# A conditioned transformer block: a new order of GpSimd, SP and VectorE near the end of the attention loop, the MLP code written into the branches, modulation products on two column tiles

## The chip, the cores and the metric

One core of a Trainium2 chip. It has five engines that run their own instruction streams and wait for each other on semaphores: TensorE (PE, matrix products into PSUM), VectorE (DVE), ScalarE (ACT), GpSimd (POOL), and SyncE (SP), which here only issues DMAs. The metric is the time of one execution in microseconds on the device; what counts is the median of several.

## The reference

A block with attention and an MLP; both results are layer-normalised, modulated by rows computed from a condition vector, gated and added to the residual.

```python
ada = silu(c @ ada1_w + ada1_b) @ ada2_w + ada2_b                  # (2, 6*256)
shift_msa, scale_msa, gate_msa, shift_mlp, scale_mlp, gate_mlp = split(ada, 6)
attn = attention(x, mask, 16 heads of 16) @ proj_w + proj_b        # x: (2, 1024, 256)
x = x + gate_msa * (layernorm(attn) * (1 + scale_msa) + shift_msa)
mlp = gelu(x @ fc1_w + fc1_b) @ fc2_w + fc2_b                      # 256 -> 1024 -> 256
x = x + gate_mlp * (layernorm(mlp) * (1 + scale_mlp) + shift_mlp)
```

In this reference the mask given to the block is true for the last keys of a sequence (at most 256 of 1024), and only those are attended to.

## The kernel before

Every engine's stream is written out by hand, in program order; semaphores are the only link. No scheduler reorders anything.

The first part projects q, k and v, and splits q and k into bfloat16 parts (`qst`, `kst`). It reads a flag that says whether only the last 256 keys matter. Then each engine has two branches, `If_eq(r, 0)` for that case, which runs here, and `If_ne(r, 0)` for the general one.

The loop of the fast branch goes over 8 units (a batch and four heads) of 8 chunks each. TensorE interleaves three things in `chunk_pair`: scores from which VectorE reads maxima (`use`, L845, read by L1234), scores transposed (L852), whose exponentials ScalarE takes (L1078), and the products with v (L863, four 32-column tiles). The maxima of unit u are split into three bfloat16 parts by GpSimd (`split(u)`, L460 to L468), transposed by TensorE (L880), copied by VectorE (L1229) and sent into `qst` by SP (`stack_maxima(u)`, L558). Among the uses of unit 4 stand the three `ada` steps, which compute the modulation rows (`ada2`, L835, read by `modulation_row`, L1217); GpSimd folds the gates into them (`fold`), SP writes them to DRAM (`modulation_out`) and reads them back to all partitions (`modulation_back`, L553).

The rows that come out of the attention go to DRAM (`rows_out`, L562). Two units at a time, a pair v, they come back as denominators and numerators (`rows_back(v)`, L567, L568). VectorE takes the reciprocal (`reciprocal_of(v)`, L455), SP stores it and reads it back spread over the head's columns (`reciprocals_back(v)`, L573, L575), and GpSimd multiplies (`normalise(v, n)`, L690). GpSimd also computes the low parts of the MLP weights (`low_weights`, L659) and adds the shift to blocks of x (`shift_x`, L698).

Then come four blocks of 512 tokens. A block's projection is L903 (`project`, block 0's inside the loop), its first norm is on VectorE (`mm_out` L1255, `moments`, `variances` L1270, `centre` L1277, `finish` L1298), with the root on GpSimd (`reciprocal_root`, L706). `finish` writes x1, which TensorE transposes (`transpose_x1`, L915). The first product of the MLP is `fc1`, its gelu is on ScalarE, VectorE subtracts the high part (`hidden_low`, L1311), `fc2` follows. GpSimd adds the second shift to x1 (`residual`, L758). Between `fc1(t)` and the second half of `fc2(t)` stand the norm of block t+1 on VectorE and, on TensorE, the transposes of t+1 and the projection of t+2. Before the change these four blocks stand behind the two branches, so each engine jumps over its general branch to reach them.

Of the kernel before, what the change touches and what calls it, by code (L numbers as in the profile page):

```python
# [24 lines left out]
ALU = mybir.AluOpType  # L25
# [3 lines left out]
NB, S, C, H = 2, 1024, 256, 16  # L29
# [22 lines left out]
ADA_UNIT = 4  # L52
MASKED = 1.0e30
# [5 lines left out]
def cond_block(nc, xT, x, cT, mask, mask_cols, ident, wqkv, wp, bp, w1, b1, w2, b2, wa1, ba1, wa2, ba2, out):  # L59
# [3 lines left out]
    with ExitStack() as ctx:  # L63
# [39 lines left out]
        mrows = mods[0:NB, 0, :, :].rearrange("b m c -> b (m c)")  # L103
        mrow = mods[0:NB, 0, :, :]
# [139 lines left out]
        for u in range(UNITS):  # L244
            for s_ in range(2 * QT):
# [3 lines left out]
                if u == ADA_UNIT and s_ < 6 and s_ % 2 == 1:  # L249
                    USES.append(("ada", s_ // 2))  # L250
# [3 lines left out]
        def uses_before(g):  # L254
# [3 lines left out]
            ada = min(max(g - CHUNKS * (ADA_UNIT - 1) + 4, 0) // 2, 3)  # L258
# [83 lines left out]
        def general_pe(pe, ada2, scores, scores_T, with_v):  # L342
# [20 lines left out]
            for n in range(3):  # L363
                ada2(n, 4 + n).then_inc(g_ada, 1)
            pe.wait_ge(g_mods, 3)
# [106 lines left out]
        def _(sp):  # L472
# [73 lines left out]
            def modulation_out():  # L546

                sp.wait_ge(mods_set, 4)
                sp.dma_start(mods_dram, mrows).then_inc(mrows_dma, 16)

            def modulation_back():
                sp.wait_ge(mrows_dma, 16)
# [29 lines left out]

            with nc.sync.register("sp_flag") as r:
                sp.wait_ge(consts, 5)
                sp.reg_load(r, flag[0:1, 0:1])
                with sp.If_eq(r, 0):
# [18 lines left out]
                    mlp_loads()  # L605
                    stack_maxima(5)
# [3 lines left out]
                    load_x(0)  # L610
                    load_x(1)
# [14 lines left out]
                    reciprocals_back(3)  # L626
                with sp.If_ne(r, 0):
# [11 lines left out]

            for t in range(2):  # L640
                sp.wait_ge(x1_done, t + 1)
                load_x(t + 2)
            for t in range(3):
                sp.wait_ge(fin_done, t + 1)
                sp.dma_start(od[:, 4 * t:4 * t + 4, :], fin[t % 2][:, :, :]).then_inc(out_dma[t % 2], 16)
            for half in range(2):
                sp.wait_ge(fin_done, half + 4)
                sp.dma_start(od[:, 12 + 2 * half:14 + 2 * half, :],
                             fin[1][:, 2 * half:2 * half + 2, :]).then_inc(out_dma[1], 16)
            sp.wait_ge(out_dma[0], 32)  # L650
            sp.wait_ge(out_dma[1], 48)
# [3 lines left out]
        def _(pool):  # L655
# [22 lines left out]
            def fold():  # L678

                for h0 in (0, 3):  # L680
                    gate = mrow[:, h0 + 2, :]
# [740 lines left out]
```

## Time and profile before

| | |
|---|---|
| median of 3 runs | 284.9 us (282.2 to 284.99) |
| the profiled execution | 283.83 us, of it span 281.9 |
| TensorE busy | 253.7 us (90%), 1405 records |
| VectorE busy | 189.2 us (67%) |
| ScalarE busy | 133.3 us (47%) |
| GpSimd busy | 73.7 us (26%) |
| chain that ended last, by engine | PE 63%, DVE 19%, issue 9%, DMA 4%, POOL 2%, ACT 2% |
| a block of x (512 KB), issue to landing | 8.0 us, median of 4 |

The span is the profiler's time from first to last instruction. The chain follows the execution back from its last instruction, at each step to what released it. "Issue" is time in which an engine waited for nothing that the profile shows. In rows, `[13.32 <-DMA r_split<-reciprocals]` is the engine's idle time ahead of the instruction, and what ended it.

### The profile page before, as it was taken

The page shows a single profiled execution, that of the slowest core. Times are in us where ns is not written, and L with a number is a line of the kernel's source. Part 1 is how long each engine was busy: PE and PEld are TensorE (multiplying, and loading weights), DVE is VectorE, ACT ScalarE, POOL GpSimd, SP SyncE. Part 2 cuts the span into 40 slices and gives each one's busy share as a digit, 9 for nine tenths or more (in the row PEclk, how much of TensorE's full clock was granted, in tenths as well). Part 3 has the DMA queues.
Part 4 walks back from the last instruction along what each step waited for, and adds up shares of the span by engine and source line. Part 5 has one row for each costly group of instructions (what it writes and reads, how often), then busy time and mean ns, then how long its engine had stood idle before and what let it go on. Part 6 is the DMA issues. An engine that isn't in the chain of part 4 may idle for free.

```text
span 281.9 us, 3884 instructions
## 1 busy us (share of the span) xinstructions
PE 253.7 (90%) x1405; PEld 157.2 (56%) x1405; DVE 189.2 (67%) x404; ACT 133.3 (47%) x184; POOL 73.7 (26%) x89
## 2 busy tenths in 40 slices
PE   7999697999999992999998599779999999999990
PEld 2464225344423341334251288679989988998890
DVE  3356996998957983598209306952097849699955
ACT  1253001487745684598959408503292139209400
POOL 0246310101105105341556200941001161013100
PEclk9999955899999997799999669959999999999998
DMA  7879996275625462283284426020000020002021
GB/s 185 248 169 222 217 215 174 94 160 145 228 80 117 120 163 63 92 208 122 86 298 135 142 90 128 22 74 2 0 0 3 0 77 1 0 2 74 0 96 56
DMA packets 19062, 30.38 MB, mean 108 GB/s; under 512 B 3840, under 2 KB 12192, under 8 KB 18909
## 3 DMA queue, kind: packets, MB, share of 16 engines
q1 hardware_dynamic: 18747, 29.99, 40.1%
q8 instruction: 14, 0.23, 0.3%
q10 hardware_dynamic: 290, 0.07, 0.1%
q14 instruction: 11, 0.09, 0.1%
HBM read 15.42 MB, written 6.43 MB: 78 GB/s over the span
## 4 chain that ended last, share of the span: by engine, by line
PE 63%; DVE 19%; issue 9%; DMA 4%; POOL 2%; ACT 2%; SPq 0%; DVEq 0%; POOLq 0%
PE PS L845 10%; PE PS L863 8%; PE PS L993 7%; PE PS L852 7%; PE PS L995 7%; PE PS L994 7%; PE PS L808 6%; DVE hidden_low L1311 5%; PE PS L903 5%; DVE y L1277 4%; DVE nmax L1234 3%; DVE stats L1263 3%; PE PS L835 2%; DMA r_split<-attention_rows 2%; DMA r_x<-in_xT 2%
## 5 line engine op out<-in xcount | busy, mean ns | idle before, releaser
L1234 DVE TENSOR_REDUCE nmax<-PS 128x2 f32<-128x512 f32 x128 | 80.1, 683 | 9.2 <-PE PS L845 8.9
L1078 ACT ACTIVATE r_x<-PS 128x1024 f32<-128x1024 f32 x64 | 62.8, 1026 | 33.0 <-PE PS L852 32.3
L845 PE MATMUL PS<-kst,r_qst 97*128 97x256 bf16 x256 | 48.9, 298 | 4.5 <-DVE nmax L1234 4.2
L845 PEld LDWEIGHTS PS<-kst,r_qst 97*128 97x128 bf16 x256 | 21.5, 103 | 48.9 <-DVE nmax L1234 32.8
L993 PE MATMUL PS<-w_high,hidden_high 128*128 128x256 f32 x128 | 38.4, 300 | 3.8 <-DVE hidden_low L1311 3.8
L852 PE MATMUL PS<-r_qst,kst 100*128 100x512 bf16 x128 | 38.9, 391 | 0.7 <-issue 0.4
L1111 ACT ACTIVATE hidden<-PS,b1s 128x512 f32<-128x512 f32 x32 | 22.1, 690 | 35.4 <-PE PS L995 32.8
L1311 DVE TENSOR_TENSOR hidden_low<-hidden,hidden_high 128x512 fp32r<-128x512 f32 x32 | 23.6, 741 | 20.6 <-ACT hidden_high L1112 19.7
L994 PE MATMUL PS<-w_low,hidden_high 128*128 128x256 f32 x128 | 37.4, 292 | 0.0
L995 PE MATMUL PS<-w_high,hidden_low 128*128 128x256 f32 x128 | 37.4, 292 | 0.0
L863 PE MATMUL PS<-r_x,vaug 128*32 128x512 f32 x256 | 35.6, 630 | 0.0
L993 PEld LDWEIGHTS PS<-w_high,hidden_high 128*128 128x128 f32 x128 | 25.7, 201 | 5.0 <-DVE hidden_low L1311 4.8
L706 POOL TENSOR_TENSOR nwt<-nwt,halves 128x4 f32<-128x4 f32 (+1 forms) x9 | 10.0, 1111 | 65.5 <-DVE nwt L1270 65.3
L994 PEld LDWEIGHTS PS<-w_low,hidden_high 128*128 128x128 f32 x128 | 25.8, 201 | 0.2
L995 PEld LDWEIGHTS PS<-w_high,hidden_low 128*128 128x128 f32 x128 | 25.7, 201 | 0.0
L993 PE MATMUL PS<-x1T_high,w_high 128*128 128x512 f32 x64 | 25.1, 393 | 0.0
L994 PE MATMUL PS<-x1T_low,w_high 128*128 128x512 f32 x64 | 24.9, 390 | 0.0
L995 PE MATMUL PS<-x1T_high,w_low 128*128 128x512 f32 x64 | 24.9, 389 | 0.0
L1112 ACT ACTIVATE hidden_high<-PS,b1s 128x512 fp32r<-128x512 f32 x32 | 21.8, 682 | 0.0
L903 PE MATMUL PS<-wps,r_attn 128*128 128x256 f32 x64 | 17.3, 432 | 2.3 <-issue 2.3
L690 POOL TENSOR_TENSOR r_attn<-r_split 128x1024 f32<-128x1024 f32 x4 | 9.7, 2417 | 35.4 <-DMA r_split<-reciprocals 35.4
L852 PEld LDWEIGHTS PS<-r_qst,kst 100*128 100x128 bf16 x128 | 11.9, 100 | 9.9 <-ACT r_x L1078 7.1
(79 smaller groups left out, 296.3 us busy)
## 6 DMA issues: line engine op xcount, KB each, us to landing
r_qst<-r_split SPq DMA_DIRECT2D x24, 256.0 KB, 5.4
attention_rows<-r_ots SPq DMA_DIRECT2D x8, 512.0 KB, 2.9
r_x<-in_xT SPq DMA_DIRECT2D x4, 512.0 KB, 7.7
r_split<-attention_rows SPq DMA_DIRECT2D x4, 512.0 KB
r_split<-reciprocals SPq DMA_DIRECT2D x4, 512.0 KB
x_block<-in_x SPq DMA_DIRECT2D x4, 512.0 KB, 8.0
kst<-r_split SPq DMA_DIRECT2D x12, 128.0 KB, 6.7
r_attn<-in_wa SPq DMA_DIRECT2D x1, 1536.0 KB, 7.6
```

What stands on the lines that cost most here:

```text
L845: return nc.tensor.matmul(bank, at_head(qst[0:MAX_ROW, :, P * tile:P * (tile + 1)], 16 * b + 4 * g + i), at_head(kst[0:MAX_ROW, :, b, :], ...
L852: last = nc.tensor.matmul(PS[:, 2 * slot_ + i % 2, :], at_head(kst[0:ROWS, :, b, P * kt:P * (kt + 1)], 4 * g + i), at_head(qst[0:ROWS, :, ...
L863: last = nc.tensor.matmul(PS[32 * h:32 * (h + 1), 7, :], v_of(kt, h), probs[:, k % 4, i, :], start=kt == 0, stop=kt == KT - 1, tile_positi ...
L903: last = nc.tensor.matmul(PS[:, 4 + tile // 2, C * (tile % 2):C * (tile % 2 + 1)], attn[:, 2 * (t // 2) + c, at:at + P], wps[:, c, :], sta ...
L993: nc.tensor.matmul(out, a[0], b[0], start=start, stop=False)
L994: nc.tensor.matmul(out, a[0], b[1], start=False, stop=False)
L995: return nc.tensor.matmul(out, a[1], b[0], start=False, stop=stop)
L1078: nc.scalar.activation(probs[:, k % 4, :, :], PS[:, 2 * slot_:2 * slot_ + 2, :], ACT.Exp, scale=float(D) ** -0.5).then_inc(signal, 1)
L1111: nc.scalar.activation(hid[:, n % 4, :], bank, ACT.Gelu, bias=b1s[:, f:f + 1])
L1112: nc.scalar.activation(hidh[:, f, :], bank, ACT.Gelu, bias=b1s[:, f:f + 1]).then_inc(gelu_done, 1)
L1234: nc.vector.tensor_reduce(nmax[:, u % 2, 2 * pr:2 * pr + 2, qt], PS[:, 4 + n % 3, :].rearrange("p (i t) -> p i t", i=2), AX.X, ALU.max, ne ...
L1311: nc.vector.tensor_tensor(hidl[:, f, :], hid[:, n % 4, :], hidh[:, f, :], ALU.subtract).then_inc(hidl_set, 1)
```

## The change

Four edits that go together; the arithmetic is the same.

- GpSimd: `split(5)` stands ahead of `normalise(0, 1)`; the two `shift_x` stand ahead of the last two weight splits. SP: `modulation_out` stands ahead of unit 5's maxima, `modulation_back` ahead of unit 6's, and the first two loads of x behind the reciprocals of the second pair.
- VectorE: `first_norm1()` stands ahead of `reciprocal_of(2)`.
- The code of the four blocks (and SP's `results`) becomes a function that is called at the end of each branch, on all engines.
- The modulation rows are kept as two halves of 768 columns, at partitions 0 and 32. Each `ada` step makes both halves at once in two 32-column tiles, so there are two steps (512 and 256 columns of each half) in place of three.

```diff
-                if u == ADA_UNIT and s_ < 6 and s_ % 2 == 1:
-                    USES.append(("ada", s_ // 2))
+                if u == ADA_UNIT and s_ in (1, 5):
+                    USES.append(("ada", s_ // 4))
...
-                sp.dma_start(ba2s[0:NB, :], ba2[None, :].to_broadcast([NB, 6 * C])).then_inc(ba2_loaded, 16)
+                for h, rows in enumerate((HALF_AT, NB)):
+                    sp.dma_start(ba2s[HALF_AT * h:HALF_AT * h + rows, 0:3 * C],
+                                 ba2[3 * C * h:3 * C * (h + 1)][None, :].to_broadcast([rows, 3 * C])).then_inc(ba2_loaded, 16)
...
                     mlp_loads()
+                    modulation_out()
                     stack_maxima(5)
                     rows_out(3)
                     rows_stored(1)
                     rows_back(1)
-                    load_x(0)
-                    load_x(1)
+                    modulation_back()
                     stack_maxima(6)
                     rows_out(4)
                     reciprocals_back(1)
-                    modulation_out()
+                    load_x(0)
+                    load_x(1)
                     stack_maxima(7)
                     rows_out(5)
-                    modulation_back()
...
                     split(4)
+                    split(5)
                     normalise(0, 1)
-                    split(5)
                     for n in range(3):
                         low_weights(n)
                     split(6)
-                    low_weights(3)
-                    low_weights(4)
+                    for n in range(3, 6):
+                        low_weights(n)
                     split(7)
                     normalise(1, 2)
-                    for n in range(5, 8):
-                        low_weights(n)
                     shift_x(0)
                     shift_x(1)
+                    low_weights(6)
+                    low_weights(7)
                     reciprocal_root(0, 0)
                     normalise(2, 3)
                     normalise(3, 4)
+                    blocks()
...
+                at, size = BLK * n, (BLK, C)[n]
                 for k in range(KC):
-                    last = nc.tensor.matmul(PS[0:NB, bank, :], sil[:, 2, NB * k:NB * (k + 1)],
-                                            wa2s[:, k, BLK * n:BLK * (n + 1)], start=k == 0, stop=k == KC - 1)
+                    for h in range(2):
+                        last = nc.tensor.matmul(PS[HALF_AT * h:HALF_AT * h + NB, bank, 0:size], sil[:, 2, NB * k:NB * (k + 1)],
+                                                wa2s[:, k, 3 * C * h + at:3 * C * h + at + size], start=k == 0, stop=k == KC - 1,
+                                                tile_position=(0, HALF_AT * h))
...
                     transpose_x1(0, 0)
                     products(STEPS - 2)
                     transpose_x1(0, 1)
+                    blocks()
...
-                    reciprocal_of(dve, 2)
                     first_norm1()
+                    reciprocal_of(dve, 2)
                     x1T_low(0)
                     reciprocal_of(dve, 3)
+                    blocks()
```

GpSimd from the split of unit 4 on (the CAST and TENSOR_TENSOR on `nmsp` and `nmrest` are a split, `r_attn` is a normalise, `w_low` the weight splits). Before:

```order
L468 CAST nmsp<-nmrest 128x32
L690 TENSOR_TENSOR r_attn<-r_split 128x1024
L460 CAST nmsp<-nmax 128x32
L462 TENSOR_TENSOR nmrest<-nmax,nmsp 128x32
L464 CAST nmsp<-nmrest 128x32
L466 TENSOR_TENSOR nmrest<-nmrest,nmsp 128x32
L468 CAST nmsp<-nmrest 128x32
L659 TENSOR_TENSOR w_low<-w1s,w_high 128x2x256 x3
```

In the changed kernel:

```order
L469 CAST nmsp<-nmrest 128x32
L461 CAST nmsp<-nmax 128x32
L463 TENSOR_TENSOR nmrest<-nmax,nmsp 128x32
L465 CAST nmsp<-nmrest 128x32
L467 TENSOR_TENSOR nmrest<-nmrest,nmsp 128x32
L469 CAST nmsp<-nmrest 128x32
L699 TENSOR_TENSOR r_attn<-r_split 128x1024
L667 TENSOR_TENSOR w_low<-w1s,w_high 128x2x256 x3
```

The five instructions of unit 5's split have moved ahead of the normalise of the first pair.

SP from the second pair's rows on (`r_split<-attention_rows` are the rows coming back, `r_qst<-nmT` the maxima, `r_split<-reciprocals` the reciprocals coming back). Before:

```order
L567 DMA r_split<-attention_rows 128x1x64
L568 DMA r_split<-attention_rows 128x1x1024
L544 DMA x_block<-in_x 128x4x256 x2
L558 DMA r_qst<-nmT 3x32x128
L562 DMA attention_rows<-r_ots 128x1024
L573 DMA reciprocals<-r_split 128x64
L575 DMA r_split<-reciprocals 128x1x1024
L549 DMA modulation<-mods 2x1536
L558 DMA r_qst<-nmT 3x32x128
L562 DMA attention_rows<-r_ots 128x1024
L553 DMA mods<-modulation 128x3072
```

In the changed kernel, from the rows going out on:

```order
L553 DMA modulation<-mods 2x768 x2
L563 DMA r_qst<-nmT 3x32x128
L567 DMA attention_rows<-r_ots 128x1024
L572 DMA r_split<-attention_rows 128x1x64
L573 DMA r_split<-attention_rows 128x1x1024
L558 DMA mods<-modulation 128x3072
L563 DMA r_qst<-nmT 3x32x128
L567 DMA attention_rows<-r_ots 128x1024
L578 DMA reciprocals<-r_split 128x64
L580 DMA r_split<-reciprocals 128x1x1024
L547 DMA x_block<-in_x 128x4x256 x2
```

The modulation rows have moved forward by one unit and more, the two blocks of x back behind the reciprocals.

VectorE from the copy of the last unit's maxima on (`r_split<-r_split` is a reciprocal, the y and x_0 rows are the first norm). Before:

```order
L1229 COPY nmT<-PS 96x128
L455 RECIPROCAL r_split<-r_split 128x64
L1255 TENSOR_TENSOR y<-PS,bps 128x512 x2
L1263 BN_STATS stats<-y 128x6 x4
L1268 BN_AGGR mv<-stats 128x2 x4
L1270 TENSOR_SCALAR nwt<-mv 128x4
L1277 SCALAR_TENSOR_TENSOR y<-y,mv,mods 128x256 x4
```

In the changed kernel, from the end of the first norm on:

```order
L1302 SCALAR_TENSOR_TENSOR nwt<-nwt 128x4
L1312 SCALAR_TENSOR_TENSOR x_0<-y,nwt,x_block 128x256 x4
L456 RECIPROCAL r_split<-r_split 128x64
L1319 TENSOR_TENSOR x1T_low<-PS,x1T_high 128x512 x2
L456 RECIPROCAL r_split<-r_split 128x64
L1325 TENSOR_TENSOR hidden_low<-hidden,hidden_high 128x512 x2
```

The reciprocal of the third pair has moved from ahead of the first norm to behind it, and block 0's hidden parts follow the fourth reciprocal without a jump.

## Rows read from the trace of the kernel before

**Rows 1.** The page's 40 slices: TensorE's granted clock, in tenths of full speed.

```profile
PEclk9999955899999997799999669959999999999998
```

**Rows 2.** Timeline of GpSimd, 86 to 118: start, duration, instruction, idle before.

```profile
95.08 0.21 POOL L468 CAST nmsp<-nmrest 128x32 bf16<-128x32 f32 x1
108.61 2.34 POOL L690 TENSOR_TENSOR r_attn<-r_split 128x1024 f32<-128x1024 f32 x1 [13.32 <-DMA r_split<-reciprocals]
...
112.10 0.21 POOL L468 CAST nmsp<-nmrest 128x32 bf16<-128x32 f32 x1
```

**Rows 3.** Timeline of all engines, 86 to 118.

```profile
106.33 1.94 ACT L1078 ACTIVATE r_x<-PS 128x1024 f32<-128x1024 f32 x2
...
112.45 0.31 PE L880 MATMUL PS<-identb,nmsp 128*96 128x128 bf16 x1 [5.26 <-POOL nmsp L468]
...
116.04 1.94 ACT L1078 ACTIVATE r_x<-PS 128x1024 f32<-128x1024 f32 x2 [7.26 <-PE PS L852]
```

**Rows 4.** Chain that ended last, 60 to 92: start, duration, what.

```profile
72.05 0.99 PE PS L863 x8
...
74.90 1.00 PE PS L863 x8
...
76.87 1.81 PE PS L835 x4
...
88.61 0.99 PE PS L863 x8
```

**Rows 5.** Timeline of all engines, 118 to 148.

```profile
138.13 2.37 POOL L690 TENSOR_TENSOR r_attn<-r_split 128x1024 f32<-128x1024 f32 x1 [0.91 <-DMA r_split<-reciprocals]
...
141.78 3.72 PE L903 MATMUL PS<-wps,r_attn 128*128 128x256 f32 x16
...
147.46 0.55 DVE L455 RECIPROCAL r_split<-r_split 128x64 f32<-128x64 f32 x1 [8.95 <-DMA r_split<-attention_rows]
```

**Rows 6.** Timeline of SP's DMA queue from 118 on.

```profile
131.10 0.65 SPq L575 DMA_DIRECT2D r_split<-reciprocals  x1
...
139.91 0.42 SPq L553 DMA_DIRECT2D mods<-modulation  x1
...
148.80 0.43 SPq L573 DMA_DIRECT2D reciprocals<-r_split  x1
...
165.25 0.34 SPq L573 DMA_DIRECT2D reciprocals<-r_split  x1
169.34 0.63 SPq L575 DMA_DIRECT2D r_split<-reciprocals  x1
170.55 16.79 SPq L544 DMA_DIRECT2D x_block<-in_x  x2
```

**Rows 7.** Timeline of all engines, 146 to 192.

```profile
147.93 1.22 DVE L1255 TENSOR_TENSOR y<-PS,bps 128x512 f32<-128x512 f32 x2
...
154.24 1.67 DVE L1298 SCALAR_TENSOR_TENSOR x<-y,nwt,x_block 128x256 f32<-128x256 f32 x4
...
161.64 6.36 PE L903 MATMUL PS<-wps,r_attn 128*128 128x256 f32 x16 [2.31 <-issue]
...
170.71 0.69 DVE L1311 TENSOR_TENSOR hidden_low<-hidden,hidden_high 128x512 fp32r<-128x512 f32 x1 [5.49 <-ACT hidden_high L1112]
```

**Rows 8.** Timeline of GpSimd, 176 to 212.

```profile
176.56 2.62 POOL L690 TENSOR_TENSOR r_attn<-r_split 128x1024 f32<-128x1024 f32 x1 [14.17 <-DMA r_split<-reciprocals]
179.29 1.39 POOL L706 TENSOR_TENSOR nwt<-nwt,halves 128x4 f32<-128x4 f32 x1
180.65 2.76 POOL L758 TENSOR_TENSOR residual<-x,mods 128x1024 f32<-128x1024 f32 x1
```

**Rows 9.** Timeline of VectorE, 176 to 212: two centring groups.

```profile
179.73 0.87 DVE L1277 SCALAR_TENSOR_TENSOR y<-y,mv,mods 128x256 f32<-128x256 f32 x2
...
181.12 2.96 DVE L1277 SCALAR_TENSOR_TENSOR y<-y,mv,mods 128x256 f32<-128x256 f32 x2
```

**Rows 10.** Timeline of TensorE, 184 to 196: the projection of block 2.

```profile
191.68 3.62 PE L903 MATMUL PS<-wps,r_attn 128*128 128x256 f32 x16
```

More of the change, by code:

```diff
@@ L52 @@
 ADA_UNIT = 4
+HALF_AT = 32
+HALF_ROWS = HALF_AT + NB
 MASKED = 1.0e30
@@ L638, in _ @@
                     load_x(1)
[L640 to L651, printed above, removed]
+                    results()
         @block.gpsimd
@@ L706, in reciprocal_root, with residual, blocks @@
                 nc.gpsimd.tensor_tensor(nwt[:, half, 0, part], nwt[:, half, 3, part], halves[:, part], ALU.pow).then_inc(rstd_set, 1)
+            def residual(t):
+                if t == 0:
+                    pool.wait_ge(attn_ready, 4)
+                if t >= 2:
+                    pool.wait_ge(fin_done, t - 1)
+                pool.wait_ge(x1_done, t + 1)
+                nc.gpsimd.tensor_tensor(resid[t % 2][:, :, :], x1[t % 2][:, :, :],
+                                        mods[:, t // 2, 3:4, :].to_broadcast([P, 4, C]), ALU.add).then_inc(resid_set, 1)
+            def blocks():
+                reciprocal_root(0, 1)
+                residual(0)
+                residual(1)
+                for t in range(1, 3):
+                    shift_x(t + 1)
+                    reciprocal_root(0, t + 1)
+                    reciprocal_root(1, t - 1)
+                    residual(t + 1)
+                reciprocal_root(1, 2)
+                reciprocal_root(1, 3, (0, 2))
+                reciprocal_root(1, 3, (2, 4))
             pool.wait_ge(v_evac, NB * KT)
@@ L1134, in _ @@
                     warm_up()
-                    features(0)
+                    for t in range(4):
+                        features(t)
                 with act.If_ne(r, 0):
@@ L1154, in _ @@
                         x1T_out(0, c)
-                    features(0)
-            warm_up()
-            for t in range(1, 4):
-                features(t)
+                    for t in range(4):
+                        features(t)
         @block.vector
@@ L1323, in first_norm1, with blocks @@
                 finish(0, 0)
+            def blocks():
+                for t in range(4):
+                    if t:
+                        mm_out(1, t - 1, 0)
+                    hidden_low(t, 0)
+                    if t:
+                        mm_out(1, t - 1, 1)
+                    half, of = (0, t + 1) if t < 3 else (1, 2)
+                    hidden_low(t, 1)
+                    if t < 3:
+                        mm_out(0, t + 1, 0)
+                    hidden_low(t, 2)
+                    if t < 3:
+                        mm_out(0, t + 1, 1)
+                    hidden_low(t, 3)
+                    moments(half, of, 0)
+                    hidden_low(t, 4)
+                    moments(half, of, 1)
+                    variances(half)
+                    hidden_low(t, 5)
+                    centre(half, of, 0)
+                    centre(half, of, 1)
+                    hidden_low(t, 6)
+                    centre(half, of, 2)
+                    centre(half, of, 3)
+                    hidden_low(t, 7)
+                    finish(half, of)
+                    if t < 3:
+                        x1T_low(t + 1)
+                    if 1 <= t < 3:
+                        for i in range(2):
+                            moments(1, t - 1, i)
+                        variances(1)
+                        for tile in range(4):
+                            centre(1, t - 1, tile)
+                        finish(1, t - 1)
+                for i in range(2):
+                    tiles = (2 * i, 2 * i + 2)
+                    mm_out(1, 3, i)
+                    moments(1, 3, i)
+                    variances(1, tiles)
+                    for tile in range(*tiles):
+                        centre(1, 3, tile)
+                    finish(1, 3, tiles)
             with nc.vector.register("dve_flag") as r:
```

171 lines of the change are left out of this document (65 added, 106 removed).

## The prediction

> **What bounds the kernel now.** I read the 40-slice part of the page first. TensorE is busy for 90% of the span, so an end-to-end gain has to come from stretches in which it waits or runs at the lower clock. The PEclk row shows three such stretches behind the first third [rows 1]; a slice is 7.05 us: slices 16 and 17 (105.7 to 119.8), 23 and 24 (155 to 169) and 27 (183 to 190). Then I read the timeline of each one, the chain of waits and the SP queue.
>
> First dip: a wait in GpSimd's order. It ends the split of unit 4's maxima at 95.29, then stands 13.32 us for the DMA that brings the reciprocals, normalises the first two units (108.61 to 110.95), and only then splits unit 5 (done at 112.31) [rows 2]. TensorE's transpose of unit 5's maxima idles 5.26 us for that, and the exponentials, which had run at 106.33, come again only at 116.04 [rows 3]. Nothing in the split needs the reciprocals.
>
> Second dip: the end of the loop. VectorE starts the first norm at 147.93, straight behind the reciprocal of the third pair of units at 147.46, for whose DMA it had stood 8.95 us [rows 5, 7], although the first projection ran from 141.78 to 145.50 [rows 5]. x1 of block 0 is ready at 155.91. The projection of block 1 then starts after 2.31 us of "issue", which is the end of the branch, and its 16 records take 6.36 us [rows 7], against 3.62 us for the same work at the full clock [rows 10].
>
> Third dip: block 0's VectorE work, from 170.71 on. In it two centring instructions take 2.96 us where the two before took 0.87 [rows 9].
>
> **The change part by part.** Times are told on the clock of the profile before.
>
> *Unit 5's split ahead of the first normalise.* A pair of exponentials goes by every 2.85 us in steady state (72.05 to 74.90) [rows 4]; the pair after 106.33 should be at 109.18 and came at 116.04 [rows 3]: 6.86 us, made of the idle 5.26 and of TensorE's slow restart. By the same count (four pairs a unit) the split would end at 95.29 + 11.4 = 106.7, before the reciprocals land at 108.6, so normalise(0,1) isn't delayed either. Worth: -6.8 us. What is late next is SP: it must wait for that normalise (110.95) before it reads the next rows back, and VectorE's second reciprocal stands in the middle of its reads of the scores. I count 0 for that, bound 0 to 3.
>
> *Modulation products on two column tiles.* One of the three steps costs 1.81 us on TensorE; the products of the attention around them are 13.71 us apart over three intervals (74.90 to 88.61), where 8.55 is normal: 5.16 us for the three, all of it on the path [rows 4]. The change makes the same products in two steps, of 512 and of 256 columns, each with two 32-column tiles at once. The trace of before has such tiles at work in the products of the attention: 8 records on four tiles take 0.99 us [rows 4], where one modulation step needs 1.81 for 4 records. If the tiles overlap, the cost is 1.8 + 0.9 = 2.6 after rounding, so -2.6; if they don't, 5.2 and 0. I take the overlap. GpSimd's fold has as many instructions as before, on other partitions, and lies in idle time; so do the two extra DMAs, of the bias and of the rows (an SP issue takes 0.42 to 0.65 us [rows 6]).
>
> *Modulation and x in the SP queue.* Sending the rows out moves past unit 5's maxima; the fold is long done, and SP idles there. Bringing them back (1.5 MB, issued at 139.91 before [rows 6]) now comes about 20 us earlier, so the first norm no longer waits for it. In its place the first two blocks of x (1 MB) are issued behind the reciprocals of the second pair (131.10) [rows 6]. Those landed at 138.1, normalise(1,2) ended at 140.50, and TensorE wanted it at 141.78 [rows 5]: 1.28 us of cover for sharing the queue with x. I count 0, bound 0 to 3.
>
> *First norm ahead of the third reciprocal.* The second half of the projection is there at 145.5. From the second y instruction's end (149.15) to x1 it takes 6.76 us [rows 7]; from 146.15 that gives x1 at 152.9, 3 us earlier. This is before the last exponentials, so TensorE's transposes need not wait. The price: the third reciprocal moves from 147.46 to 152.9, and SP's store of it from 148.80 [rows 6] to 153.5, +4.7. On that hang, one behind another, its way back, normalise(2,3), the fourth pair's rows, the fourth reciprocal (stored at 165.25, back from 169.34 [rows 6]) and normalise(3,4).
>
> *Code inside the branches.* TensorE no longer jumps before block 1: -2.31, and without the idle its projection should take 3.62, not 6.36. With the earlier x1, it ends that work some 8 us sooner. But the gain is not kept. VectorE must still do the fourth reciprocal first, now near 169.9, before block 0's hidden parts, which began at 170.71 [rows 7]. They would be through by 182: before they took from 170.71 to 184.8 (181.12 + 2.96 and one more hidden part of 0.69 [rows 7, 9]), less the 2.1 that the centring lost. normalise(3,4) now ends at 179.18 + 4.7 = 183.9, and GpSimd's root for block 1 stands behind it: 1.47 us more [rows 8], 185.4. Then GpSimd goes on with residual(0), 2.76 us [rows 8]. Before, VectorE's centring began inside that residual and came out only when it was over [rows 9]; now it's VectorE's finish of block 1 that meets it. So 188.1, plus 1.67 for x1 [rows 7] and about 0.6 for the short steps before it (estimate): 190.4. TensorE idles until then, transposes (1.0) and projects block 2 in 3.62 to 6.36 us, depending on the clock. End: 195.0 to 197.8, before 191.68 + 3.62 = 195.30 [rows 10]. If the finish slips in ahead of the residual, 2.8 less. I take +1.1, bounds -3.0 and +2.5. Behind this TensorE is nearly always busy, and I count nothing.
>
> The Trainium skill (SBUF — State Buffer, "Who interferes with whom") says that a VectorE instruction with two SBUF inputs and a GpSimd instruction that reads SBUF exclude each other, the first to start holding the port for all of its length. Rows 9 agree (2.96 against 0.87). By that rule the finish waits out the residual, by its absence the term would be -1.7.
>
> *The jump at the end.* It is still there, behind the results, for every engine. SP's took 0.58 us between its last issue in the branch (169.34 + 0.63) and the next at 170.55 [rows 6]; on the path now: +0.6.
>
> The Trainium skill (Runtime: NRT & Kernel Launch, "Instruction fetch mechanics") says that a taken branch out of the fetched window must wait for a DMA of code. By that rule the end could cost what TensorE's jump cost, which is rival 3.
>
> Sum: -6.8 - 2.6 + 1.1 + 0.6 = -7.7. The profiled execution took 283.83 (281.9 of it span), 1.07 below the median 284.9; 283.83 - 7.7 = 276.1, and I add 0.4 for a median between the two: **276.5 us**.
>
> **The rivals.** 1: VectorE's finish isn't held by the residual. For it: VectorE waits for the same root and may start first. Against: GpSimd went from root to residual without a gap [rows 8]. Price -2.8 and some clock: 273.2.
> 2: the first dip's wait moves. Either the fourth unit's rows come back too late for the second reciprocal, or x in the queue holds the reciprocals beyond their 1.28 us of cover [rows 5]. TensorE then idles in the loop, with a slow restart: +1 to +4, 277.5 to 280.5.
> 3: SP's jump at the end costs 2.31 like TensorE's [rows 7]: 278.2. Against: SP's own row, 0.58.
> 4: the column tiles don't overlap: +2.6, 279.1. Against: the 0.99 us of the attention's products.
> 5: slower. On GpSimd x plus shift now stands ahead of the last two weight splits and of the first root. If x lands late, all of these wait, the first norm with them, and the whole chain to normalise(3,4), one for one. It turns slower than before when x lands about 8 us later than at the estimated 140 (132.2 and the 8.0 of the table's landing). For it: it shares the queue with the reciprocals. Against: that would be twice the landing time.
> 6: the change doesn't do what it says: TensorE's first dip comes back at the same place because another wait (unit 5's maxima on VectorE or SP) ends equally late. Then 276.5 + 6.8 = 283.3.
>
> **How the numbers follow.** Forecast 0.42; rival 1 0.19, 2 0.18, 3 0.08, 4 0.05, 5 0.03, 6 0.05. The range reaches from rival 1 with the full clock as well (272) to rival 2's upper half (280.5); outside stay rivals 5 and 6 and the ends. About 1% (2.85 us) is what a measurement of this kernel can tell from no change: faster is all but 5 and 6 and a sliver of 2, 0.91; same, rival 6 and part of 5, 0.06; slower 0.03.
>
> **What the profile of the changed kernel would show.** GpSimd: unit 5's split right behind unit 4's in time of reads, no 13 us gap in front of it; TensorE: no 5 us idle before that transpose, and PEclk at 9 in slices 15 to 17. Two modulation steps, about 1.8 and 0.9 us. The projection of block 1 some 10 us after x1's first tiles, without "issue" ahead, in 3.6 us. Then a new gap: TensorE waiting for VectorE's hidden parts and x1 of block 1, VectorE for the fourth reciprocal's DMA, then for GpSimd's root and residual. Wrong would be: an idle TensorE in the loop's last third, a long wait of GpSimd for x, or a tail in which TensorE goes straight on from block 0 to block 1.

## The result

The changed kernel takes 280.5 us (median of 20 runs, 276.6 to 283.2), the kernel before 283.5 us (20 runs, 279.5 to 288.1). The ratio is 0.9893, with an interval of 0.985 to 0.9936: faster by 1.1%. 276.5 was forecast, 8.4 us below the 284.9 known then; 3.0 came. Ratios leave disturbed runs out; in the last series of experiments only 4 of 17 runs of the kernel before were left, so versions are compared with one another by their medians there.

The profiled execution of the changed kernel took 278.34 us, of it span 276.9. It lies 2.2 us below its median, and why is part of the story. Its granted clock, from the page's 40 slices, answers to [rows 1]; a slice is 6.92 us now:

```profile
PEclk9999855599999999999999997759999999999996
```

The dip at the first normalise is gone, and so is the one at the end of the loop. One dip is left, in slices 25 to 27 (166 to 187).

GpSimd's timeline from 72 to 126 answers to [rows 2]:

```profile
93.45 0.21 POOL L469 CAST nmsp<-nmrest 128x32 bf16<-128x32 f32 x1
103.86 0.21 POOL L461 CAST nmsp<-nmax 128x32 bf16<-128x32 f32 x1 [10.20 <-DVE nmax L1248]
...
107.62 2.37 POOL L699 TENSOR_TENSOR r_attn<-r_split 128x1024 f32<-128x1024 f32 x1 [2.34 <-DMA r_split<-reciprocals]
```

Unit 5's split now waits only for VectorE's maxima and ends at 105.28, ahead of the reciprocals. ScalarE's next pairs of exponentials and TensorE's transpose, from the timelines from 103 on ([rows 3]):

```profile
104.81 1.94 ACT L1093 ACTIVATE r_x<-PS 128x1024 f32<-128x1024 f32 x2
...
107.53 1.94 ACT L1093 ACTIVATE r_x<-PS 128x1024 f32<-128x1024 f32 x2 [0.27 <-PE PS L867]
```
```profile
105.52 0.22 PE L895 MATMUL PS<-identb,nmsp 128*96 128x128 bf16 x1
```

No idle time stands ahead of the transpose, and the exponentials go on after 2.72 us. The chain of waits shows the modulation products ([rows 4]):

```profile
76.46 0.99 PE PS L878 x8
...
78.43 1.81 PE PS L849 x8
...
83.71 0.75 PE PS L849 x6
...
87.69 1.00 PE PS L878 x8
```

Twice the records in the same 1.81 us: the two column tiles overlap. Three intervals of products take 11.23 us in place of 13.71.

What came in their place is seen in SP's queue, first one row of the kernel before that [rows 6] leave out, then the changed kernel's from 60 to 180, and in the timelines of GpSimd from 120 and TensorE from 132 on ([rows 5]):

```profile
128.56 0.42 SPq L573 DMA_DIRECT2D reciprocals<-r_split  x1
```
```profile
112.24 0.45 SPq L558 DMA_DIRECT2D mods<-modulation  x1
118.68 0.84 SPq L563 DMA_DIRECT2D r_qst<-nmT  x1
119.56 0.45 SPq L567 DMA_DIRECT2D attention_rows<-r_ots  x1
120.06 0.42 SPq L578 DMA_DIRECT2D reciprocals<-r_split  x1
125.56 0.64 SPq L580 DMA_DIRECT2D r_split<-reciprocals  x1
126.24 1.01 SPq L547 DMA_DIRECT2D x_block<-in_x  x2
```
```profile
133.86 2.34 POOL L699 TENSOR_TENSOR r_attn<-r_split 128x1024 f32<-128x1024 f32 x1 [5.14 <-DMA r_split<-reciprocals]
```
```profile
136.34 3.69 PE L918 MATMUL PS<-wps,r_attn 128*128 128x256 f32 x16 [2.99 <-POOL r_attn L699]
```

The store of the second pair's reciprocals took 5.50 us from its issue to the next (2.5 before: 128.56 to 131.10), their way back to the normalise 8.3 (7.0 before: 131.10 to 138.13), and TensorE stood 2.99 us ahead of the first projection, which before had 1.28 us to spare. The list of DMA issues from 112 to 134 gives the reason (the last number is issue to landing in us):

```profile
mods<-modulation SPq DMA_DIRECT2D x1, 1536.0 KB, 11.9
attention_rows<-r_ots SPq DMA_DIRECT2D x2, 512.0 KB, 6.6
x_block<-in_x SPq DMA_DIRECT2D x2, 512.0 KB, 9.3
```

The modulation rows, issued 0.66 us behind the numerators, took 11.9 us to land and were still moving when unit 4's rows and the reciprocals were stored.

The tail, from the timelines of GpSimd, VectorE and TensorE ([rows 8 to 10]):

```profile
173.85 2.38 POOL L699 TENSOR_TENSOR r_attn<-r_split 128x1024 f32<-128x1024 f32 x1 [15.04 <-DMA r_split<-reciprocals]
176.19 1.01 POOL L715 TENSOR_TENSOR nwt<-nwt,halves 128x4 f32<-128x4 f32 x1
177.17 2.34 POOL L724 TENSOR_TENSOR residual<-x,mods 128x1024 f32<-128x1024 f32 x1
```
```profile
171.23 0.16 DVE L1298 TENSOR_SCALAR nwt<-nwt 128x4 f32<-128x4 f32 x1
177.24 2.29 DVE L1300 TENSOR_TENSOR nwt<-nwt 128x4 f32<-128x4 f32 x1 [5.85 <-POOL nwt L715]
```
```profile
181.69 1.97 PE L930 MATMUL PS<-identf,x 128*128 128x128 f32 x8 [4.78 <-DVE x L1312]
183.45 5.02 PE L918 MATMUL PS<-wps,r_attn 128*128 128x256 f32 x16
```

VectorE waits for GpSimd's root, and its step on 128x4 numbers then takes 2.29 us: it starts 0.07 us after the residual and ends with it. TensorE waits 4.78 us for x1 of block 1 and projects block 2 slowly.

### The profile page after: what moved, and what is told of

Same layout as the page of the kernel before. It is cut to its first block, busy times and chain, and to the rows that moved or that the text cites. A ratio compares the mean times of both kernels' runs of the same rounds, so it can differ in the third digit from the quotient of the medians.

```text
span 276.9 us, 3890 instructions
## 1 busy us (share of the span) xinstructions
PE 249.1 (90%) x1409; PEld 156.1 (56%) x1409; DVE 187.0 (68%) x403; ACT 131.4 (47%) x182; POOL 72.6 (26%) x89
## 4 chain that ended last, share of the span: by engine, by line
PE 57%; DVE 17%; DMA 11%; issue 8%; POOL 3%; ACT 1%; SPq 1%; DVEq 0%; POOLq 0%
PE PS L860 12%; PE PS L878 7%; PE PS L867 7%; PE PS L991 6%; DMA r_split<-reciprocals 5%; PE PS L993 5%; PE PS L992 5%; PE PS L820 4%; PE PS L918 4%; DVE hidden_low L1325 4%; DVE nmax L1248 3%; DVE y L1291 3%; POOL r_attn L699 3%; DMA reciprocals<-r_split 3%; DMA r_x<-in_xT 2%
## 5 line engine op out<-in xcount | busy, mean ns | idle before, releaser
L860 PE MATMUL PS<-kst,r_qst 97*128 97x256 bf16 x256 | 49.8, 305 | 3.6 <-DVE nmax L1248 3.4
L918 PE MATMUL PS<-wps,r_attn 128*128 128x256 f32 x64 | 15.9, 406 | 3.0 <-POOL r_attn L699 3.0
L461 POOL CAST nmsp<-nmax 128x32 bf16<-128x32 f32 x8 | 1.7, 211 | 63.3 <-DVE nmax L1248 60.7
```

Source lines behind the costliest of these rows:

```text
L860: return nc.tensor.matmul(bank, at_head(qst[0:MAX_ROW, :, P * tile:P * (tile + 1)], 16 * b + 4 * g + i), at_head(kst[0:MAX_ROW, :, b, :], ...
L918: last = nc.tensor.matmul(PS[:, 4 + tile // 2, C * (tile % 2):C * (tile % 2 + 1)], attn[:, 2 * (t // 2) + c, at:at + P], wps[:, c, :], sta ...
```

## The experiments

All but the first are edits of the changed kernel. "Store" is the time from the issue of the second pair's store to the next issue; "wait" is TensorE's idle time ahead of the projection of block 0, "projection" what its 16 records take; "fourth" is the start of the fourth normalise; "end" runs from the end of SP's last issue to the end of the span. All five come from one profile each; medians are over all runs. The runs of the kernel before that were taken beside the x, y and z versions had medians of 284.7, 283.8 and 284.9, so a difference of 1 us between medians of two series says nothing.

| version | median us (runs) | ratio to before (interval) | store | wait | projection | fourth | end |
|---|---|---|---|---|---|---|---|
| kernel before | 283.5 (20) | 1 | 2.54 | 0 | 3.72 | 176.56 | 2.2 |
| changed | 280.5 (20) | 0.9893 (0.985 to 0.994) | 5.50 | 2.99 | 3.69 | 173.85 | 4.0 |
| x1 changed, again | 280.45 (6) | 0.9867 (0.978 to 0.995) | 6.41 | 3.23 | 5.38 | 176.97 | 3.9 |
| x2 rows back late | 281.29 (12) | 0.9945 (0.990 to 0.999) | 2.55 | 0.21 | 3.69 | 177.64 | 4.0 |
| x3 residual later | 277.32 (6) | 0.9811 (0.975 to 0.988) | 5.65 | 3.00 | 5.38 | 175.06 | 4.2 |
| x4 results outside | 280.9 (6) | none | 6.60 | 3.83 | 5.38 | 176.13 | 4.3 |
| y1 split behind | 284.31 (12) | 1.007 (1.003 to 1.011) | 2.56 | 0 | 3.72 | 181.13 | 4.3 |
| y2 three steps | 281.11 (12) | 0.9946 (0.989 to 1.000) | 3.93 | 1.50 | 3.69 | 175.26 | 2.8 |
| y3 reciprocal first | 277.5 (6) | 0.9853 (0.978 to 0.993) | 6.08 | 3.10 | 3.69 | 172.07 | 4.5 |
| y4 VectorE outside | 277.72 (6) | 0.9834 (0.975 to 0.992) | 5.73 | 3.12 | 3.69 | 174.21 | 2.8 |
| z1 half the rows | 275.42 (6) | 0.9813 (0.972 to 0.991) | 4.30 | 1.79 | 3.69 | 171.81 | 2.8 |
| z2 four edits | 270.47 (6) | 0.9628 (0.954 to 0.972) | 3.68 | 0.86 | 3.69 | 169.50 | 2.8 |
| z3 TensorE outside | 281.24 (12) | 0.992 (0.984 to 1.000) | 4.63 | 2.29 | 3.69 | 171.17 | 4.1 |
| z4 three edits | 274.48 (6) | 0.9742 (0.960 to 0.988) | 6.13 | 3.42 | 6.29 | 175.09 | 2.8 |

**x1, the changed kernel again.**

> The changed kernel, unaltered, timed and profiled a second time. If the missing gain lies in fixed waits (the projection of block 0 held 3.0 us by the reciprocals' DMA, SP's end 1.8 us longer), this profile shows both again and a ratio to the kernel before of 0.985 to 0.992. If it is spread from run to run (start of the loop, granted clock), the start of the loop, 1.56 us later than before in the first profile, falls back to within 0.5 us and the wait ahead of the projection is under 1.5 us.

Both waits are there again. This execution (281.31 us) lies 0.8 us above the median of all, and it shows what the first profile had been spared. TensorE's timeline, and the granted clock (third number from the right, of 1) in the stretches from 134 to 146:

```profile
137.29 5.38 PE L918 MATMUL PS<-wps,r_attn 128*128 128x256 f32 x16 [3.23 <-POOL r_attn L699]
```
```profile
138.00:142.00 4.00, 4.00 (x12) 3.21 (x12) 0.69 (x1) 0.00 (x0) 4.00 (x3) 0.59 0.17 35
142.00:146.00 4.00, 3.93 (x24) 1.20 (x26) 3.15 (x12) 2.86 (x4) 2.66 (x3) 1.00 0.40 118
```

Behind the idle 3.23 us the granted clock was 0.59 in the mean from 138 to 142, the lower level for most of it, and the projection took 5.38 us. The fourth normalise comes 3.1 us later than in the first profile, of which 0.95 is the reciprocals' (134.81 against 133.86) and 1.7 the projection's. The start of the loop is not the cause between these two: GpSimd's fold begins at 85.30 here and at 85.22 there.

**x2, the modulation rows back late.**

```diff
                     rows_back(1)
-                    modulation_back()
...
                     rows_out(5)
+                    modulation_back()
```

> Only the read-back of the modulation rows (1.5 MB) goes back to its old place in the SP queue, behind the rows of unit 5. Theory 1, that these 1.5 MB delay the store of the second pair's reciprocals and so the projection: the store-to-read-back distance falls from 5.5 to about 2.5 us, the wait ahead of the projection from 3.0 to under 0.7 us; the first norm then has to wait for the rows, which land some 8 us after about 131, so x1 of block 0 does not come earlier, and the total stays within 1.5 us of the changed kernel. Theory 2, that the two blocks of x behind the reciprocals delay them: the wait ahead of the projection stays at 2.5 to 3.5 us and the total gets 1 to 3 us worse.

Theory 1. The store falls to 2.55 and the wait to 0.21, though x is still issued behind the reciprocals; SP's queue, GpSimd's and TensorE's timelines:

```profile
121.13 0.42 SPq L578 DMA_DIRECT2D reciprocals<-r_split  x1
123.68 0.64 SPq L580 DMA_DIRECT2D r_split<-reciprocals  x1
```
```profile
132.12 2.37 POOL L699 TENSOR_TENSOR r_attn<-r_split 128x1024 f32<-128x1024 f32 x1 [2.32 <-DMA r_split<-reciprocals]
```
```profile
134.64 3.69 PE L918 MATMUL PS<-wps,r_attn 128*128 128x256 f32 x16 [0.21 <-POOL r_attn L699]
```

x is not free, though: the way back took 8.4 us (123.68 to 132.12) without the rows too, against 7.0 in the kernel before, where x had gone ahead. In the thirteen profiles with x behind the reciprocals it takes 8.0 to 8.5 us, so x seems to use up the 1.28 us of cover; no run moves x alone. The first norm pays for the late rows, as expected; VectorE's timeline:

```profile
140.44 1.29 DVE L1269 TENSOR_TENSOR y<-PS,bps 128x512 f32<-128x512 f32 x2 [9.35 <-DMA mods<-modulation]
```

**x3, the residual behind x1 of block 1.**

```diff
-                pool.wait_ge(x1_done, t + 1)
+                pool.wait_ge(x1_done, max(t + 1, 2))
```

> The first residual on GpSimd waits until x1 of block 1 is there, too, so that it can't run during VectorE's finish of that block. Theory 1, that the residual holds VectorE: the finish's first step takes 0.15 us in place of 2.29, x1 of block 1 comes 2.1 us earlier, TensorE's wait ahead of the transposes falls from 4.8 to about 2.7 us, and the total falls by 2 us (ratio to the kernel before lower by 0.007). Rival, that VectorE's step is only queued behind the root's semaphore: the step stays long and the total stays within 0.5 us.

Theory 1. VectorE's timeline, and TensorE's waits:

```profile
178.44 0.16 DVE L1300 TENSOR_TENSOR nwt<-nwt 128x4 f32<-128x4 f32 x1 [6.24 <-POOL nwt L715]
```
```profile
PE PS L930 <- DVE x L1312: 2.7, 1, 2.7
```

The step takes 0.16 in place of 2.29 us, the wait is 2.7 in place of 4.8, and the kernel is 3.1 us faster by the medians, 1.6 by the ratios of one series (0.9811 against 0.9867).

**x4, SP's results behind the branches.**

```diff
                     reciprocals_back(3)
-                    results()
...
                     load_x(1)
-                    results()
+            results()
```

> Only SP's results move back behind the two branches, so that SP jumps in the middle of the kernel and not at the end; all other engines as changed. Theory 1, that SP's jump is what made the end longer: from SP's last issue to the end of the span 2.6 us in place of 4.4, total 1.8 us less (ratio lower by 0.006). Rival, that another engine's jump (VectorE ends last of the others) sets the end too: 1 us or less is won.

Neither the end (4.3 us) nor the time moved. SP's jump isn't what lengthens the end.

**y1, unit 5's split behind the normalise.**

```diff
-                    split(5)
                     normalise(0, 1)
+                    split(5)
```

> Of the changed kernel only GpSimd's split of unit 5 goes back behind the first normalise. Theory 1, that this order made TensorE's first dip: the idle 5 us ahead of the transpose of unit 5's maxima and the slow restart are back, the loop ends 6 to 7 us later than in the changed kernel. What is left at the end depends on what the wait ahead of the projection of block 0 does: the transfer of the modulation rows then has time to land, so that wait (3.0 us) disappears, and the total is 2.5 to 5 us worse than the changed kernel. Rival, that the loop is bound by the DMA chain (rows back, reciprocals, normalise): the total is within 1.5 us of the changed kernel.

Theory 1, both ways: GpSimd's 13.83 us and TensorE's 5.65 us of idle time are back, and the wait ahead of the projection is gone. The timelines of GpSimd and TensorE; the second row of TensorE's is the transpose of the last unit's maxima, which stands at 129.53 in the changed kernel:

```profile
107.12 2.34 POOL L699 TENSOR_TENSOR r_attn<-r_split 128x1024 f32<-128x1024 f32 x1 [13.83 <-DMA r_split<-reciprocals]
```
```profile
110.95 0.31 PE L895 MATMUL PS<-identb,nmsp 128*96 128x128 bf16 x1 [5.65 <-POOL nmsp L469]
...
139.31 0.22 PE L895 MATMUL PS<-identb,nmsp 128*96 128x128 bf16 x1
...
143.06 3.72 PE L918 MATMUL PS<-wps,r_attn 128*128 128x256 f32 x16
```

The loop ends 9.8 us later, more than the 6 to 7 expected: behind the idle time the granted clock was 0.50 in the mean from 111 to 119, where the kernel before shows 0.76 from 112 to 120. By the medians y1 is 3.8 us slower than the changed kernel and 0.5 us slower than the kernel before beside it (0.7% by the ratio). Without the new order of the split, the rest of the change gained nothing.

**y2, three modulation steps.** The products, the bias, the fold and the rows' DMA are those of the kernel before, too. Part of the edit:

```diff
...
-                if u == ADA_UNIT and s_ in (1, 5):
-                    USES.append(("ada", s_ // 4))
+                if u == ADA_UNIT and s_ < 6 and s_ % 2 == 1:
+                    USES.append(("ada", s_ // 2))
...
```

> Of the changed kernel only the modulation products go back to three steps on the whole array, with the rows at partitions 0 and 1. Theory 1: the three steps cost 5.2 us of the loop in place of 2.7, and since TensorE and the chain of DMAs both move with the loop, the total is 2 to 3 us worse than the changed kernel. Rival, that the gain is swallowed by the reciprocals' DMA behind it: under 1 us.

The rival by the medians (0.6 us), between the two by the ratios (1.5: 0.9946 against 0.9893). The loop loses its 2.5 us again (three steps of 1.81, 1.81 and 1.70), but the wait ahead of the projection falls to 1.50, and its end is short (2.8).

**y3, the third reciprocal ahead of the first norm.**

```diff
-                    first_norm1()
                     reciprocal_of(dve, 2)
+                    first_norm1()
```

> Of the changed kernel only VectorE's third reciprocal goes back ahead of the first norm. Its rows are issued back at 138.3 and the projection's second half is ready at 140.0, so the reciprocal runs near 142 to 143 and holds the first norm by 1 to 3 us, while SP's store of it comes 3 to 5 us earlier. Theory 1, that in the tail the chain of DMAs from this reciprocal to the fourth normalise sets the time, not x1 of block 0: the fourth normalise comes 3 to 5 us earlier and the total falls by 2 to 4 us. Rival, that x1 of block 0 sets the tail: TensorE's first transposes come 1 to 3 us later and the total rises by as much.

Theory 1 in sign. The timelines of VectorE and GpSimd:

```profile
141.69 0.55 DVE L456 RECIPROCAL r_split<-r_split 128x64 f32<-128x64 f32 x1 [10.53 <-DMA r_split<-attention_rows]
```
```profile
172.07 2.37 POOL L699 TENSOR_TENSOR r_attn<-r_split 128x1024 f32<-128x1024 f32 x1 [14.80 <-DMA r_split<-reciprocals]
```

x1 of block 0 came later (149.4 against 147.3), and the fourth normalise came 1.8 us earlier than in the first profile, not 3 to 5. It is 3.0 us faster by the medians, 1.1 by the ratios (0.9853 against 0.9893), whose intervals overlap.

**y4, VectorE's blocks behind its branches.**

```diff
                     reciprocal_of(dve, 3)
-                    blocks()
...
                     x1T_low(0)
-                    blocks()
+            blocks()
```

> Only VectorE's code of the four blocks moves back behind its two branches; all other engines as changed. SP's results outside left the end as long as it was (4.25 us from SP's last issue to the end of the span, 2.2 in the kernel before). Theory 1, that VectorE's jump at its end does it: 4.0 to 4.3 falls to about 2.2, total 1.5 to 2 us less (ratio lower by 0.005 to 0.007), while VectorE's jump in the middle is hidden by its wait for the gelu. Rival, that another engine (TensorE, GpSimd, ScalarE) or the end of the program itself does it: the end stays at 4 us.

Theory 1 for the end, which falls from 4.0 to 2.8 us. The total is 2.8 us lower by the medians, 1.7 by the ratios with overlapping intervals; what is more than the 1.2 of the end isn't explained. And y2 and z1, in which VectorE's blocks are inside, have 2.8 as well. Both also change VectorE's and GpSimd's code by an instruction or more.

**z1, half of the modulation rows.**

```diff
                     rows_back(1)
-                    modulation_back()
+                    modulation_back(0)
...
                     reciprocals_back(3)
+                    modulation_back(1)
                     results()
```

Each call reads one batch's rows, with a semaphore of its own that the shift and the first norm of block 2 wait for.

> Of the changed kernel only the read-back of the modulation rows is split: the rows of batch 0 (768 KB) at the same place, those of batch 1, wanted from block 2 on, behind the last reciprocals. Theory 1, that these bytes stand in the way of the second pair's reciprocals and so open the new wait ahead of the projection of block 0 (3.0 to 3.8 us): the store of the reciprocals falls from 5.5 or more to about 2.6 us, the wait to under 1 us, the fourth normalise comes about 2.5 us earlier, and the total falls by 2 to 4 us (ratio near 0.978). Rival, that the two blocks of x or the loop's own chain hold the reciprocals: the store falls, but the wait stays over 2 us and the total within 1 us.

Theory 1, by half: the store falls to 4.30 and the wait to 1.79, and the projection keeps the full clock. TensorE's timeline:

```profile
133.85 3.69 PE L922 MATMUL PS<-wps,r_attn 128*128 128x256 f32 x16 [1.79 <-POOL r_attn L701]
```

The median is 5.1 us below the changed kernel's, of which 1.2 is the shorter end; by the ratios (0.9813 against 0.9893) it is 2.3 us, and the intervals overlap.

**z2, four edits in one.** z1, x3, y4, and the third reciprocal inside the first norm:

```diff
                 variances(0)
+                between()
                 for tile in range(4):
                     centre(0, 0, tile)
...
-                    first_norm1()
-                    reciprocal_of(dve, 2)
+                    first_norm1(lambda: reciprocal_of(dve, 2))
```

> The split rows, the first residual behind x1 of block 1, VectorE's code of the blocks outside its branches, and the third reciprocal inside the first norm (behind the variances), all in one. If the losses found one by one are independent (about 3, 2.4, 1.4 and 2 us), the total falls to about 272 us (ratio 0.955 to 0.965). If they cover each other (they all lie on one chain in the tail, so that TensorE's own work, fc1 and fc2 of block 0, ends last once they are gone), it stays at 274 to 276.

270.5 us, a little below the 272 expected for independent losses. It beats both kernels, by 10 us and by 13. Singly, z1, x3, y4 and y3 are 5.1, 3.2, 2.8 and 3.0 us below the changed kernel by their medians, 14.1 together: the gains add up for the larger part, not in full. The reciprocal runs where VectorE has to wait for nothing:

```profile
140.45 0.65 DVE L1288 TENSOR_SCALAR nwt<-mv 128x4 f32<-128x4 f32 x1
141.01 0.54 DVE L456 RECIPROCAL r_split<-r_split 128x64 f32<-128x64 f32 x1
141.48 1.57 DVE L1297 SCALAR_TENSOR_TENSOR y<-y,mv,mods 128x256 f32<-128x256 f32 x4
```

**z3, TensorE's blocks behind its branches.** As y4, on TensorE.

> Of the changed kernel only TensorE's code of the four blocks goes back behind its two branches. The prediction gave 2.31 us for the jump and 2.7 for the lower clock behind it, and said that the chain of DMAs in the tail swallows both. Theory 1: the jump and the slow projection of block 1 are back (start 2 us later, 6 us long in place of 3.6), but the projection of block 2 and the total stay within 1 us of the changed kernel. Rival, that TensorE's stream sets the tail: 4 to 5 us worse.

Theory 1. TensorE's timeline:

```profile
150.04 0.89 PE L918 MATMUL PS<-wps,r_attn 128*128 128x256 f32 x3 [1.95 <-issue]
155.78 5.24 PE L918 MATMUL PS<-wps,r_attn 128*128 128x256 f32 x13 [4.85 <-issue]
...
178.91 0.58 PE L991 MATMUL PS<-w_high,hidden_high 128*128 128x256 f32 x1 [2.87 <-DVE hidden_low L1324]
```

The jump is back with 1.95 us, and three records later the stream stops again, for 4.85 us, without a releaser in the profile. The projection of block 1 ends at 161.02, against 154.13 in the changed kernel. Yet the median is 0.7 us higher, inside the noise: TensorE had to wait for VectorE afterwards anyway. In this one execution something was lost all the same: the fourth normalise came 2.7 us earlier than in the first profile of the changed kernel, and the projection of block 2 ended 0.5 us later (189.0). VectorE's hidden parts had begun 2.1 us later, at 163.74, and two groups of its centring met GpSimd's normalise and residual (3.03 and 2.96 us in place of 0.88 and 0.87).

**z4, the three edits with whole rows.** z2 without z1.

> As the version with all four edits, but with the modulation rows read back whole, as in the changed kernel. Beside it this gives the price of the split rows once the tail's other waits are gone: theory 1, 2.5 to 4 us worse than with them, the wait ahead of the projection back at 3 us; rival, under 1 us, because the tail absorbs it.

Theory 1: 4.0 us above z2, in the same series and with the same end. The wait is back at 3.42, and the projection took 6.29 us behind it.

## Why the prediction was wrong

**Unit 5's split: right.** TensorE's 5.26 us are gone, and with y1 they are back. From the products ahead of the first modulation step to the transpose of the last unit's maxima the loop takes 63.2 us in the kernel before (74.83 to 138.03) and 53.1 and 54.1 in the two profiles of the changed one: 9.1 to 10.1 less, for this and the modulation products together; 6.8 and 2.6 were said. y1 takes 63.3, more than the split alone should give back, which fits its clock: it stayed low for longer. By the second normalise (133.86 against 140.48 in y1) it would be 6.6 us, next to the 6.8, but by luck: the 133.86 hold the new delay of the reciprocals. At the end of the kernel 3.8 us are left between y1 and the changed kernel.

**Modulation products: right.** The tiles overlap, 2.5 us are gained in the loop, 2.6 was said.

**Modulation and x in the SP queue: the step that failed.** "I count 0, bound 0 to 3", and the mechanism was put down to x. The value lay at the bound or past it. The 1.28 us of cover met 3.0 us more on the way out of the reciprocals and 1.3 more on the way back: 2.96 + 1.27 - 1.28 = 2.95 is the wait of 2.99, and the same sum gives the wait of every other version to within 0.6 us. In the eight profiles with the whole rows, the split and the two modulation steps at their new places the wait was 2.3 to 3.8 us, and in four of them (x1, x3, x4, z4) the lower clock made the projection 1.7 to 2.6 us longer. The 3.0 us on the way out are the modulation rows', as x2 and z1 show. The 1.3 on the way back stand in every version, with the rows there or not, and fit x, which takes the cover; x alone would have left the wait of 0.21 that x2 has. I had moved the rows' landing "about 20 us earlier" and asked only what it frees, not whose transfers it meets there. In kind this was rival 2, with 0.18, which put it down to x. With half of the bytes there the kernel is 3.9 us faster by the medians, the shorter end not counted (z1), and 4.0 where two versions of one series differ in nothing else (z2 against z4). That the clock behind the wait is what spreads the changed kernel's runs is argued from x1 against the first profile, not tested.

**First norm ahead of the reciprocal: right in kind.** x1 of block 0 came at 147.28, 8.6 us before the old 155.91, of which 3 are this term's by the forecast; the rest is what the loop, its later begin and the new wait leave. That the chain from the reciprocal to the fourth normalise sets the tail is what y3 says by its medians (3.0 us), less surely by its ratios; z2 changes four things at once. So the order seems to have cost more than it brought.

**The tail: right in mechanism, its time by luck.** The fourth normalise was forecast to end at 183.9 on the old clock, which is 174.5 after the loop's 9.4 us; it ended at 176.2, in a loop that began 1.56 us later. Two misses cancel there: the 3.0 us ahead of the projection, and a store of the third reciprocals in 1.64 us, where the forecast had kept the 4.40 of before. In x1 it ended at 179.35, in a loop that began 1.3 later. The finish met the residual (2.29 us for a step of 0.16), TensorE idled 4.78 us, and the projection of block 2 ended at 188.5, 6.8 us ahead of before. Rival 1 is out. What the Trainium skill (SBUF — State Buffer, "Who interferes with whom") says of a VectorE instruction with two SBUF inputs beside a GpSimd instruction that reads SBUF holds here: x3 removes the overlap, and with it 2.1 us (0.16 in place of 2.29).

**The jump at the end: mis-sized.** +0.6 was taken from SP's row; the end grew by 1.8 us, and it stays so with SP's jump out of the way (x4). y4 takes 1.2 us of it back by the place of VectorE's code, which is rival 3 in kind, with another engine. That y2 and z1 have a short end with the code inside isn't explained by a jump alone; it stays open. One thing on the pages goes with it: the queue q14, of kind "instruction", moved 12 or 13 packets in the eight profiles with an end of 3.9 to 4.5 us, and 10 or 11 in the six with 2.2 to 2.8. That would fit a last load of code; no row names the engine, and no run tests it.

**Code inside the branches: right that the gain isn't kept.** z3 gives TensorE's 6.9 us back without a change of the median that is clear of noise; its profile lets some 2 us of it reach the tail.

Put together, for the execution x1 against the profile of before: the loop -9.1; from there to the end of block 2's projection +3.9, where the forecast had +1.1 (it ends at 191.41 against 195.30, in a loop that began 1.3 later); the end +1.3, where +0.6 was said (1.7 in the span, less 0.4 outside it); and the later begin of the loop, +1.3. That is -2.6, and 281.31 - 283.83 is -2.5, where -7.7 was forecast: 2.8 us of the miss lie in the stretch with the failed step, 1.3 in the begin of the loop, 0.7 in the end and 0.3 in the loop. In the first profile the loop gives -10.1 and the stretch behind it +1.7, with the end about the same and a begin of +1.6: there the clock stayed up behind the wait, and the third reciprocals were stored in 1.64 us, against 2.15 in x1 and 4.40 in the kernel before. The begin of the loop is spread: the products ahead of the first modulation step start between 74.4 and 77.2 in the fourteen profiles, at 74.83 in the kernel before. What it depends on stays open.

## What to carry to other kernels

A transfer that is moved earlier must be costed like one that is added: list what stands in the queue where it lands, and who has how much slack there; 1.28 us of cover under 1.5 MB of new traffic is none. A gain in a loop is only worth what the next wait leaves: here the loop's 9 us became 3 at the end, the largest part of the loss through a new idle stretch of 3 us and, in some executions, the slower clock that followed it. When an engine issues a long elementwise instruction right behind the short one that another engine waits for, look at what the two share: a wait that keeps them apart took 2.1 us off the chain.

## What the runs showed that I had not expected

- The same 1.5 MB took 7.2 us to land in the kernel before and 11.9 at the new place, 0.66 us behind the 512 KB of the numerators; the 512 KB stores of the stretch took 6.6 in the median, 2.9 before. In y1, where no store of rows ran beside it, it took 11.6 at that place, and half of it 9.6 in z1: the place behind the numerators seems to count for more than the bytes, though no run changes it alone.
- Behind some 3 us of idle time TensorE's clock sometimes stayed (projection in 3.69 us) and sometimes fell (5.38 to 6.29); the first profile and x1 are the same kernel. In z3, z1, y2 and z2, with 2.29 to 0.86 us, it stayed, in one profile each.
- At its jump in z3 TensorE stopped twice, 1.95 us at the jump and 4.85 us after three more records; in the kernel before it stopped there once, for 2.31. No row names what held it the second time.
- From SP's last issue to the end of the span it takes 2.2 us in the kernel before and in its versions either 2.8 or 3.9 to 4.5; moving VectorE's code out of its branches brought 2.8 (y4), moving SP's did not (x4).
